# Cross maxima moved to their rows in two halves of the heads, with another order of the work

## The diff under test

`maxX` goes through the first eight heads for both token tiles, then through the last eight. The maxima have a tile for each half (`peakX0`, `peakX1`, `negX0`, `negX1`), so `mX` is two steps: each transposes, splits and places the rows of its own eight heads. `qkX:0` waits for the rows of the first half and `qkX:8` for those of the second. The order of the steps on every engine is written anew; the cycle starts at another step, so many lags differ by one.

```diff
     "PE": """
-... maxX:12@5
-qkS:11@3 kv:1@4 maxX:13@5 x1T@4 maxX:14@5 maxX:15@5 pvS:0@3 mX@5 q@4 pvS:1@3 vT@2 maxS:0@2 qkX:0@5 qkX:1@5 t1S:0@3
-...
+...
+maxX:8@5 qkS:8@3 kv:1@4 qkS:9@3 maxX:9@5 maxX:10@5 qkS:10@3 mX:0@5 qkS:11@3 x1T@4 maxX:11@5 pvS:0@3 maxX:12@5
+maxX:13@5 maxX:14@5 q@4 maxX:15@5 pvS:1@3 qkX:0@5 mX:1@5 maxS:0@2 qkX:1@5 maxS:1@2 maxS:2@2 qkX:2@5 vT@2 qkX:3@5
+...
     "SP": """
+kXstack:0@5 kXstack:1@5 kXstack:2@5 qXstack:0@5 qXstack:1@5 qXstack:2@5 mS@3 qSstack:0@2 mX:0@5 qSstack:1@2
+qSstack:2@2 weights:1@3 weights:0@2 loadR@3 mX:1@5 loadC@3 store@8 loadX
...
     def max_rows(...)
-                    sp.wait_ge(signal["scores" + tag], done(b - 1, "scores" + tag))
-                    w = Use("m" + tag, 0, b)
+                    sp.wait_ge(signal["scores" + tag], done(b - 1, "scores" + tag, n_scores * (k + 1)))
+                    w = Use("m" + tag, k, b)
                     sp.wait_ge(w.drained, w.n + 1)
+                    n = neg[tag][k].shape[0]
                     for part in range(2):
-                        sp.dma_start(dst[QK_ROWS + part:QK_ROWS + part + 1, :, :], neg[tag][:, part, :])\
+                        sp.dma_start(dst[QK_ROWS + part:QK_ROWS + part + 1, n * k:n * (k + 1), :], neg[tag][k][:, part, :])\
...
     def maxX_(b, u)
-                t, h = u // 8, 2 * (u % 8)
+                t, h = u // 4 % 2, HC * (u // 8) + 2 * (u % 4)
...
     def turn_max(tag, units)
-                    last = Use("max" + tag, units - 1, b)
+                    last = Use("max" + tag, units * (k + 1) - 1, b)
                     pe.wait_ge(last.drained, last.n + 1)
-                    w = Use("m" + tag, 0, b)
+                    w = Use("m" + tag, k, b)
...
-                    pe.transpose(w[:, 0:P], peak[tag][:, :], ident[:, :]).then_inc(w.filled, 1)
+                    pe.transpose(w[:, 0:P], peak[tag][k][:, :], ident[:, :]).then_inc(w.filled, 1)
...
     def qkX(b, c)
-                    pe.wait_ge(signal["maxX_stacked"], done(b, "maxX_stacked"))
+                    pe.wait_ge(signal["maxX0_stacked"], done(b, "maxX0_stacked"))
+                if c == CROSS_CHUNKS // 2:
+                    pe.wait_ge(signal["maxX1_stacked"], done(b, "maxX1_stacked"))
```

More of the change, by code:

```diff
@@ L50 @@
     "SP": """
-loadC@3 mX@5 weights:0@3 loadR@3 loadX weights:1@3 kXstack:0@4 kXstack:1@4 qXstack:0@4 kXstack:2@4 qXstack:1@4
-qXstack:2@4 mS@2 store@7 qSstack:0@1 qSstack:1@1 qSstack:2@1
+kXstack:0@5 kXstack:1@5 kXstack:2@5 qXstack:0@5 qXstack:1@5 qXstack:2@5 mS@3 qSstack:0@2 mX:0@5 qSstack:1@2
+qSstack:2@2 weights:1@3 weights:0@2 loadR@3 mX:1@5 loadC@3 store@8 loadX
 """,
     "PE": """
-kv:0@4 maxX:0@5 maxX:1@5 qkS:0@3 t2X@6 maxX:2@5 qkS:1@3 maxX:3@5 maxX:4@5 qkS:2@3 maxX:5@5 qkS:3@3 qkS:4@3 maxX:6@5
@@ L56 @@
-t3X@6 qkS:5@3 maxX:7@5 qkS:6@3 maxX:8@5 qkS:7@3 maxX:9@5 qkS:8@3 maxX:10@5 maxX:11@5 qkS:9@3 qkS:10@3 maxX:12@5
-qkS:11@3 kv:1@4 maxX:13@5 x1T@4 maxX:14@5 maxX:15@5 pvS:0@3 mX@5 q@4 pvS:1@3 vT@2 maxS:0@2 qkX:0@5 qkX:1@5 t1S:0@3
-qkX:2@5 t1S:1@3 qkX:3@5 maxS:1@2 qkX:4@5 qkX:5@5 maxS:2@2 kvS@1 qkX:6@5 maxS:3@2 qkX:7@5 maxS:4@2 qkX:8@5 t2S@3
-qkX:9@5 maxS:5@2 qkX:10@5 maxS:6@2 qkX:11@5 maxS:7@2 maxS:8@2 kX@4 qkX:12@5 maxS:9@2 qkX:13@5 maxS:10@2 qkX:14@5
-qkX:15@5 pvX:0@5 qX@4 t3S@3 mS@2 x2T@6 pvX:1@5 ffn@6 qS t1X:0@5 t1X:1@5
+maxX:2@5 qkS:2@3 t2X@6 qkS:3@3 maxX:3@5 qkS:4@3 maxX:4@5 maxX:5@5 maxX:6@5 qkS:5@3 qkS:6@3 t3X@6 qkS:7@3 maxX:7@5
@@ new lines @@
+maxX:8@5 qkS:8@3 kv:1@4 qkS:9@3 maxX:9@5 maxX:10@5 qkS:10@3 mX:0@5 qkS:11@3 x1T@4 maxX:11@5 pvS:0@3 maxX:12@5
+maxX:13@5 maxX:14@5 q@4 maxX:15@5 pvS:1@3 qkX:0@5 mX:1@5 maxS:0@2 qkX:1@5 maxS:1@2 maxS:2@2 qkX:2@5 vT@2 qkX:3@5
+t1S:0@3 qkX:4@5 qkX:5@5 t1S:1@3 qkX:6@5 maxS:3@2 qkX:7@5 kvS@1 qkX:8@5 maxS:4@2 qkX:9@5 maxS:5@2 maxS:6@2 qkX:10@5
+kX@4 qkX:11@5 qkX:12@5 t2S@3 qkX:13@5 maxS:7@2 qkX:14@5 qkX:15@5 maxS:8@2 pvX:0@5 maxS:9@2 qX@4 maxS:10@2 t3S@3 x2T@6
+mS@2 pvX:1@5 qS ffn@6 t1X:0@5 t1X:1@5 kv:0@3 qkS:0@2 maxX:0@4 maxX:1@4 qkS:1@2
@@ L61 @@
 """,
     "ACT": """
[L63 to L66, removed]
+expS:2@3 t2X@6 expS:3@3 expS:4@3 expS:5@3 expS:6@3 expS:7@3 expS:8@3 kv:1@4 expS:9@3 expS:10@3 mX:0@5 expS:11@3 kSq@4
@@ L67 @@
+x1T@4 otS:0@3 kMid@2 q@4 qSq@4 otS:1@3 mX:1@5 expX:0@5 expX:1@5 expX:2@5 expX:3@5 expX:4@5 vS@2 expX:5@5 expX:6@5
+expX:7@5 kvT@1 expX:8@5 expX:9@5 expX:10@5 expX:11@5 expX:12@5 kX@4 t2S@3 expX:13@5 expX:14@5 kXMid@4 qMid@1 qX@4
+expX:15@5 otX:0@5 qXMid@4 kHigh@1 mS@2 x2T@6 otX:1@5 qS kv:0@3 expS:0@2 expS:1@2
 """,
     "DVE": """
-maxX:10@5 maxX:11@5 ln1@4 maxX:12@5 maxX:13@5 maxX:14@5 maxX:15@5 kSum@4 mX@5 kLow@2 stats2@6 qSum@4 maxS:0@2 aggr2@6
-t1S:0@3 setFfn@5 t1S:1@3 maxS:1@2 maxS:2@2 maxS:3@2 kN@4 maxS:4@2 maxS:5@2 maxS:6@2 maxS:7@2 setGamma@4 maxS:8@2
@@ L71 @@
-fClip@7 maxS:9@2 kXRest@4 qN@4 maxS:10@2 fSum@7 ln2@6 stats3@7 aggr3@7 qXRest@4 kXLow@4 mS@2 kRest@1 ln3@7 qXLow@4
-sum1@3 stats1@3 aggr1@3 qLow@1 fBias@6 t1X:0@5 qRest t1X:1@5 maxX:0@4 maxX:1@4 maxX:2@4 maxX:3@4 maxX:4@4 maxX:5@4
-maxX:6@4 sum2@5 maxX:7@4 maxX:8@4 maxX:9@4
+maxS:5@2 maxS:6@2 fSum@7 maxS:7@2 kXRest@4 maxS:8@2 qN@4 kXLow@4 maxS:9@2 ln2@6 maxS:10@2 qXRest@4 qLow@1 qXLow@4 mS@2
+sum1@3 stats1@3 aggr1@3 qRest stats3@7 aggr3@7 t1X:0@5 t1X:1@5 fBias@6 maxX:0@4 maxX:1@4 maxX:2@4 maxX:3@4 maxX:4@4
@@ L74 @@
+maxX:5@4 maxX:6@4 sum2@5 maxX:7@4 maxX:8@4 fClip@6 ln1@3 kRest@1 maxX:9@4 maxX:10@4 mX:0@4 maxX:11@4 stats2@5 kSum@3
+kLow@1 maxX:12@4 maxX:13@4 maxX:14@4 maxX:15@4 qSum@3 mX:1@4 maxS:0@1 maxS:1@1 maxS:2@1 setGamma@2 kN@3 t1S:0@2
+t1S:1@2 maxS:3@1 aggr2@5 setFfn@2 maxS:4@1 ln3@7
 """,
     "POOL": """
-rstd3@5 rstd1@1 vX:0@2 vX:1@2 mask:0 mask:1 mask:2 mask:3 mask:4 mask:5 rsK@1 rsQ@1 rstd2@3
+rstd2@4 rstd1@1 vX:0@2 vX:1@2 mask:0 rstd3@5 mask:1 mask:2 mask:3 mask:4 mask:5 rsK@1 rsQ@1
 """,
@@ L117 @@
     "qS_stacked": 16 * SLOTS, "qX_stacked": 16 * SLOTS, "kX_stacked": 16 * SLOTS,
-    "maxS_high": 1, "maxX_high": 1, "maxS_stacked": 32, "maxX_stacked": 32,
+    "maxS_high": 1, "maxX_high": 2, "maxS0_stacked": 32, "maxX0_stacked": 32, "maxX1_stacked": 32,
     "scoresS": SELF_CHUNKS, "expS": SELF_CHUNKS, "maskedS": 6, "pvS": 2, "otS": 2,
@@ L205, in decoder_program @@
         kaX = sb("kaX", [ROWS, H, T], BF16)
-        peak = {n: sb("peak" + n, [P, P]) for n in "SX"}
-        neg = {n: sb("neg" + n, [TT * H, 2, P], BF16) for n in "SX"}
+        peak = {"S": [sb("peakS", [P, P])], "X": [sb(f"peakX{j}", [P, P]) for j in range(2)]}
+        neg = {"S": [sb("negS", [TT * H, 2, P], BF16)], "X": [sb(f"negX{j}", [TT * HC, 2, P], BF16) for j in range(2)]}
         ptS0 = sb("ptS0", [P, HC, BLOCKS, DC, QB])
@@ L335, in stacking, with max_rows @@
                 return emit
-            def max_rows(tag, dst):
+            def max_rows(tag, dst, n_scores):
                 def emit(b, k):
                     if b >= 1:
-                        sp.wait_ge(signal["scores" + tag], done(b - 1, "scores" + tag))
-                    w = Use("m" + tag, 0, b)
+                        sp.wait_ge(signal["scores" + tag], done(b - 1, "scores" + tag, n_scores * (k + 1)))
+                    w = Use("m" + tag, k, b)
                     sp.wait_ge(w.drained, w.n + 1)
+                    n = neg[tag][k].shape[0]
                     for part in range(2):
-                        sp.dma_start(dst[QK_ROWS + part:QK_ROWS + part + 1, :, :], neg[tag][:, part, :])\
-                            .then_inc(signal[f"max{tag}_stacked"], 16)
+                        sp.dma_start(dst[QK_ROWS + part:QK_ROWS + part + 1, n * k:n * (k + 1), :], neg[tag][k][:, part, :])\
+                            .then_inc(signal[f"max{tag}{k}_stacked"], 16)
                 return emit
@@ L355, in _ @@
                        "kXstack": stacking("kX", partX["k"], K_SLOTS, kaX[:, :, :].rearrange("r h t -> r (h t)"), "scoresX"),
-                       "qXstack": stacking("qX", partX["q"], Q_SLOTS, qaX[:, :, :].rearrange("r h t -> r (h t)"), "scoresX"), "mS": max_rows("S", qaS[:, :, :, :].rearrange("r x i q -> r (x i) q")),
-                       "mX": max_rows("X", qaX[:, :, :].rearrange("r h (t q) -> r (h t) q", t=TT)), "store": store})
+                       "qXstack": stacking("qX", partX["q"], Q_SLOTS, qaX[:, :, :].rearrange("r h t -> r (h t)"), "scoresX"), "mS": max_rows("S", qaS[:, :, :, :].rearrange("r x i q -> r (x i) q"), SELF_CHUNKS),
+                       "mX": max_rows("X", qaX[:, :, :].rearrange("r h (t q) -> r (h t) q", t=TT), CROSS_CHUNKS // 2), "store": store})
             for j in range(2):
@@ L482, in qkS @@
                     if b == 0:
-                        pe.wait_ge(ones_set, 3)
-                    pe.wait_ge(signal["maxS_stacked"], done(b, "maxS_stacked"))
+                        pe.wait_ge(ones_set, 4)
+                    pe.wait_ge(signal["maxS0_stacked"], done(b, "maxS0_stacked"))
                 score_free(b, "S", c)
@@ L635, in _ @@
             run("PE", {"qS": qS, "kvS": kvS, "vT": vT, "maxS": maxS_, "maxX": maxX_,
```

(40 more changed lines are left out.)

## The program it belongs to

```python
def cross(x, ctx, Wq, Wkv, Wproj, q_gamma, k_gamma):   # B, L, D = 16, 256, 256; 16 heads of 16
    q = (x @ Wq).reshape(B, L, H, hd).transpose(0, 2, 1, 3)
    kv = (ctx @ Wkv).reshape(B, Lc, 2, H, hd).transpose(2, 0, 3, 1, 4)
    k, v = (kv[0], kv[1])
    q = _rmsnorm(q, q_gamma)
    k = _rmsnorm(k, k_gamma)
    attn = jnp.einsum('bhld,bhmd->bhlm', q, k) / np.sqrt(hd)
    attn = jax.nn.softmax(attn, axis=-1)
    out = jnp.einsum('bhlm,bhmd->bhld', attn, v)
    return out.transpose(0, 2, 1, 3).reshape(B, L, D) @ Wproj

x = _layernorm(x + self_attention(x))
x = _layernorm(x + cross(x, ctx, ...))
x = _layernorm(x + ffn(x))
```

## The kernel as it stood

| | before |
|---|---|
| median of 3 runs | 694.62 us (691.75 to 696.72) |
| profiled execution's own time | 695.47 us |
| its span | 693.8 us |
| granted TensorE clock, mean | 0.988 |
| TensorE (PE) busy | 653.4 us, 94% |
| VectorE (DVE) busy | 538.8 us, 78% |
| ScalarE (ACT) busy | 435.6 us, 63% |
| GpSimd (POOL) busy | 336.4 us, 48% |

### One profiled run, no edit

The page is one execution under the profiler, slowest core; times in us unless marked ns, Lnnn a source line. Parts: engine busy times, 40 slices in busy tenths (PEclk is TensorE's granted clock), DMA queues, the critical chain, the costliest instruction groups (busy, mean ns, idle before and its releaser), DMA issues. The chain is left out here.

```text
span 693.8 us, 16011 instructions
## 1 busy us (share of the span) xinstructions
PE 653.4 (94%) x5575; PEld 454.2 (65%) x5575; DVE 538.8 (78%) x1160; ACT 435.6 (63%) x849; POOL 336.4 (48%) x306
## 2 busy tenths in 40 slices
PE   7889799999999999999999999999999999987884
PEld 4455476776767677777767677777767676544452
DVE  2464788788988888898988888898989898684824
ACT  2436486758768585857677675858576776727050
POOL 4217372635547372736545473726455554617001
PEclk9899999999999999999999999999999999999999
DMA  5043333333322233333323223333323231312100
GB/s 159 12 143 92 93 94 94 93 94 85 102 71 71 82 90 106 93 108 93 101 81 93 71 75 92 93 109 94 108 78 93 78 99 42 93 31 69 41 17 31
DMA packets 64512, 58.33 MB, mean 84 GB/s; under 512 B 9136, under 2 KB 64176, under 8 KB 64432
## 3 DMA queue, kind: packets, MB, share of 16 engines
q1 hardware_dynamic: 64432, 57.31, 29.4%
HBM read 14.81 MB, written 4.19 MB: 27 GB/s over the span
## 5 line engine op out<-in xcount | busy, mean ns | idle before, releaser
L883 DVE TENSOR_REDUCE peakX<-work 128x2 f32<-128x512 f32 x256 | 158.3, 684 | 9.6 <-PE work L463 9.5
L1106 POOL TENSOR_SCALAR_AFFINE_SELECT ptS<-ptS 128x512 f32<-128x512 f32 (+1 forms) x96 | 80.4, 844 | 143.8 <-ACT ptS L740 141.5
L748 ACT ACTIVATE ptX<-score 128x512 f32<-128x512 f32 x256 | 138.0, 621 | 9.5 <-PE score L509 8.1
L740 ACT ACTIVATE ptS<-score 128x512 f32<-128x512 f32 x192 | 103.0, 604 | 19.3 <-PE score L494 16.7
L871 DVE TENSOR_REDUCE peakS<-work 128x2 f32<-128x512 f32 (+3 forms) x176 | 104.1, 636 | 13.7 <-PE work L445 13.7
L509 PE MATMUL score<-qaX,kaX 98*128 98x256 bf16 x512 | 91.6, 276 | 7.3 <-DMA qaX<-negX 5.3
L1136 POOL TENSOR_SCALAR ve<-mv 128x2 f32<-128x2 f32 x48 | 15.9, 331 | 164.5 <-DVE mv L979 164.5
L463 PE MATMUL work<-kaX,qaX 96*128 96x256 bf16 x512 | 89.9, 273 | 4.0 <-DMA qaX<-q_parts 2.9
L1120 POOL TENSOR_TENSOR k_rsq<-k_msq,halfpow 128x32 f32<-128x32 f32 x16 | 87.2, 5451 | 2.6 <-POOL k_msq L1115 0.4
L1120 POOL TENSOR_TENSOR q_rsq<-q_msq,halfpow 128x32 f32<-128x32 f32 x16 | 86.9, 5432 | 2.3
L463 PEld LDWEIGHTS work<-kaX,qaX 96*128 96x128 bf16 x512 | 46.5, 98 | 50.8 <-issue 15.2
(11 more groups left out here) (117 smaller groups left out, 1224.8 us busy)
## 6 DMA issues: line engine op xcount, KB each, us to landing
qaS<-partS SPq DMA_DIRECT2D x96, 128.0 KB, 2.4
kaX<-k_parts SPq DMA_DIRECT2D x96, 128.0 KB, 2.4
qaX<-q_parts SPq DMA_DIRECT2D x96, 128.0 KB, 2.4
xT<-in_xT SPq DMA_DIRECT2D x16, 256.0 KB, 3.0
ctxT<-in_ctxT SPq DMA_DIRECT2D x16, 256.0 KB, 3.0
x_res<-in_x SPq DMA_DIRECT2D x16, 256.0 KB, 3.0
out<-x SPq DMA_DIRECT2D x16, 256.0 KB, 2.3
wkvx<-in_wkv SPq DMA_DIRECT2D x1, 512.0 KB, 6.2
```

The costliest lines, as they stand in the source:

```text
L740: act.activation(dst, score_of(b, "S", c)[:, :], ACT.Exp, scale=SCALE)\
L748: act.activation(ptX[:, kt, h:h + 2, :].rearrange("p h q -> p (h q)"), score_of(b, "X", c)[:, :], ACT.Exp, scale=SCALE).then_inc(signal["e ...
L883: dve.tensor_reduce(top[:, t, h:h + 2], w[:, :].rearrange("p (h k) -> p h k", h=2), AX.X, ALU.max).then_inc(w.drained, 1)
L1106: pool.affine_select(out=pt, in_=pt, compare_op=ALU.is_ge, fill=0.0, base=0, pattern=[[0, pairs], [QB, BLOCKS // 2], [0, DC], [1, QB]], ch ...
```

## On the chip

Run time went up by 1.1%.

The kernel got slower: 702.74 us (median of 4 runs, 700.77 to 705.54) against 695.15 us before, a ratio of 1.0107 with a 95% interval of 1.0077 to 1.0136. The forecast was 690 us, 682 to 697 us.

A forecast was written before the change was run, and what follows sets the result against it. TensorE was taken to bound the kernel. 694.6 - 5.3 (row waits) - 1.2 (last batch) + 2.7 (transposes) = 690.8 us, with 1 us more off for shorter waits: 690 us predicted, range 682 to 697 us.

The forecast's parts named there:

- There is no idle time that earlier rows could fill: Full pipeline, 205 to 350 us: TensorE busy for 144.19 of 145 us, so nothing to win there.
- the fill and the drain: Where the pipeline fills and drains: the gain left to win; from 495 to 640 us TensorE leaves 8.7 us.
- The price of the new order: Order of steps on every engine: no new waits counted in the sum, 1 us taken off for shorter fill and drain waits.
- The rival that was named: Self scores, now before their cycle's first cross products, wait for their rows: half a microsecond in 16 cycles, about 699 us; chance 0.10.
- The removed wait: First cross scores on TensorE: their wait for the rows of the maxima goes, six times in the trace, 5.3 us saved.
- The tail: Last batch, last maximum to first score: 2 us saved, of which 0.8 us already in the 5.3, so 1.2 us more.
- The added transposes: TensorE: 16 more transposes, at most 0.34 us each, 5.4 us together; half taken for overlap, 2.7 us added.

## Looking back

### Why the prediction was wrong: the new order made a wait for a transfer that was not part of the change

**The main cause.** The changed kernel took 702.7 us against 695.2 us because its first self maximum waits for the stacked self queries in nearly every batch, 14.3 us in all (0.4 us before). The queries have one tile, which is free only when the last self score of the batch before has read it. The old order left 8.0 us of TensorE work between that score and the first use, for six transfers that are issued in 3.8 us. The new order leaves 6.8 us, and puts two of the new row transfers among the six. With a second tile for the self queries, and every order as the change wrote it, the changed kernel took 685.2 us, and the wait was 0.3 us. From the first transpose of self maxima to the last, 15 batches apart, it took 556.6 us with one tile and 538.3 us with two; of the 18.2 us between them 14.0 us are the wait and 3.4 us the lower clock behind two of the waits.

**"There is no idle time that earlier rows could fill".** The forecast read 144.19 us of work in 145 us, from 205 to 350 us, as a stretch where nothing could be won, and looked for the gain in the fill and the drain. The reading was nearly right: the 0.81 us left were one wait for the rows, and four of the six such waits, 3.0 us of the 5.3, lay between 205 and 560 us. The use of it was not. A full engine has no slack that absorbs a new wait: TensorE's work there fell to 141.75 us, and each batch grew by 0.8 us (556.6 against 544.3 us over 15 batches).

**The price of the new order.** This is the step that failed: the sum put the waits that the new order adds at nothing, and took 1 us off for shorter ones, on no evidence; such waits stood only in the rival, at a chance of 0.10. Measured were 14.3 us of new waits. The order of every engine had been rewritten, and the diff alone shows that the row transfers stand between two groups of self queries on the DMA queue. In the trace before, the last of the six landed 5.6 to 7.2 us after the last self score in the batches of the full pipeline, with TensorE asking after 8.0 us; two transfers more, at about 0.6 us of issue each, bring the late ones to some 8.4 us, an estimate from these rows. By that estimate the longer queue alone would have made the late batches wait, and the new order took 1.2 us of the 8.0 us away besides.

**The rival that was named.** It said that the self scores would wait for the rows of their own maxima, half a microsecond a batch, about 699 us. The size was near, by luck, for the wait was another one: the self scores waited 1.8 us in all for their rows, 1.6 us before.

**The removed wait.** The 5.3 us of waiting for the rows of the cross maxima did go: no such wait is left in the changed kernel's list. But they went only together with the new order. With the halves alone in the old order the time was 695.0 us and 4.5 us of that wait stayed.

**The tail.** 2 us were expected in the last batch, where the first scores no longer need the way from the last maximum through the rows. Behind the last product for the maxima the changed kernel was 1.7 us shorter, but from the first of these products to the end it took 49.6 us, as before: four more matmuls that nothing uses and a wait of 1.4 us for VectorE's work on the feed-forward result now stand among the products. The drain did become 3.8 us shorter, from the last transpose of self maxima to the end, but ahead of this tail.

**The added transposes.** 2.7 us were expected for sixteen. TensorE was busy 8.8 us with all of them and 5.3 us before, and with the halves alone in the old order the time did not move: a ratio of 0.9993, 0.9976 to 1.0011.

**What the order is worth without the wait.** The changed kernel with a second tile is 1.5% faster than the kernel before (0.9821 to 0.987), more than the 4 to 5 us of the forecast. A second tile in the kernel before is worth 0.4% by itself. The fifteen batches took 538.3 us against 544.3 in the kernel before, and what follows them 122.1 against 126.2 us. All waits of TensorE add up to 23.8 us, against 29.5 us before. Which of the many moved steps brings this was not tried.

**The clock.** Not in the forecast: the two longest waits of the first self maximum, 1.66 and 1.76 us, were each followed by some 3.4 us at the lower level of the granted clock (1.2 GHz; 0.50 in the rows), 1.7 us lost each time. The kernel before has no such stretch between 90 and 600 us. The length of a wait does not settle it: with the two rows moved behind all six transfers, three waits of 1.78 to 1.91 us had no such stretch behind them, and why is open. The Trainium skill, "TensorE: Matmul & The Clock Gate", Part 1, says that the clock has two levels, 2.4 GHz and half of that. The trace agrees: whole stretches stand at 1.00 or at 0.50.

**Rivals that fell.** The halves themselves cost nothing that can be measured: in the old order the kernel with halves took 695.0 us, the kernel before beside it 695.4 us. Putting the two rows behind all six transfers only moved the wait, 13.2 us of it to the cross scores, and took 700.7 us. Loading the residual input later took 704.6 us and left 17.8 us of waiting. Two units of cross scores ahead of the first self maximum, 0.45 us of work, took the wait to 11.5 us and the time to 699.1 us.

### What to carry to other kernels

When a change rewrites the order of a pipeline whose engine is full, look for every transfer that starts when a buffer comes free, and compare the work left before its first use with its issue time plus its slowest landing. Transfers on one queue share that room, so moving one ahead only moves the wait; a second buffer, where it fits, takes the start away from the release. A gain in the order can hide behind such a wait: here the same order was 1.1% slower with one tile and 1.5% faster with two.

### What the runs showed of the hardware that was not expected

The landing of the last transfer of a group comes in two sizes. Counted from the end of its issue it was 1.8 to 1.9 us in eight of twelve batches of the changed kernel (4 to 15) and 3.1 to 3.3 us in four, with the same transfers in the same order around it. The kernel before shows the same, 1.8 to 1.9 us in eight and 3.1 to 3.4 us in four, with enough work left to hide it. With the load of the residual input moved away from behind them the late ones stayed, 2.8 to 3.6 us in six of twelve. In the changed kernel with a second tile, where the first three transfers leave far ahead of the last three, none came later than 2.2 us. What makes them late is open. The Trainium skill, "DMA: Bandwidth & Descriptors", "Anatomy of one DMA — SWDGE (gpsimd) path", puts the fixed part of a DMA at about 2.0 us and calls it constant. That is for DMAs issued by GpSimd, and no run here shows it: these transfers leave on the SP queue, and there the time to land was not constant.
